# Attention values computed transposed in column quarters, with the softmax sums taken from ScalarE's exponentials

## What was changed

Before, the transposed probabilities are the stationary operand and the values, with a column of ones that gives the sum of the probabilities, the moving one (17 columns a head); the result has queries on the partitions. After, a head's values, padded with zeros to 32 columns, are stationary and its probabilities (128 columns) move; the result has the output elements on the partitions, and a pair of heads shares one quarter of 32 partitions. The sums now come from the accumulator output of ScalarE's exponentials, with the sinks' sums added on VectorE. Their reciprocals are spread to 256 columns on ScalarE, turned by TensorE against the identity, and copied back to SBUF. VectorE multiplies with them ahead of the ranking's places and the norms, instead of behind, and writes the projection's input directly. The transposes of the attention's output and their copy are gone. In the orders of TensorE and ScalarE the ranking, the projection and the steps of tile 5 change places.

```diff
+        v_pad = sb("v_pad", [P, 2 * V_HALF])
+        v_own = v_pad[:].rearrange("p (u x) -> p u x", u=2)[:, :, 0:CH * PAIR_STEP]\
+            .rearrange("p u (m y) -> p u m y", y=PAIR_STEP)[:, :, :, 0:DH]
...
                     last = act.activation(p_win[:, h, :], bank[4 + g % 2][:, i * P:(i + 1) * P], ACT.Exp, scale=SCALE,
-                                          bias=less_max[:, h:h + 1])
+                                          bias=less_max[:, h:h + 1], accum_out=den[:, h:h + 1])
...
                 act_copy(b, 4)
                 h_copy(b, 4)
+                act.wait_ge(S["at_den"], b + 1)
+                copy(rden_wide[:].rearrange("p (h s) -> p h s", h=H), rden[:].unsqueeze(2).to_broadcast([P, H, DH]))\
+                    .then_inc(S["at_wide"], 1)
+                act.wait_ge(S["at_rd"], b + 1)
+                copy(rden_t[:], bank[6][:, 0:D]).then_inc(S["at_rds"], 1)
                 if b == 0:
                     centre(b, 6)
                 tanh(b, 5)
-                act.wait_ge(S["at_ot"], b + 1)
-                copy(o_t[:].rearrange("p c n -> p (c n)"), bank[6][:, 0:D]).then_inc(S["at_ots"], 1)
+                h_copy(b, 5)
+                act_copy(b, 5)
                 if b + 1 < B:
                     centre(b + 1, 0)
                     centre(b + 1, 1)
-                act_copy(b, 5)
-                h_copy(b, 5)
...
-            def at_values(b, heads):
-                if heads[0] == 0:
-                    wait_apart(pe, S["at_pts"], b * (HG + 1) + HG + 1)
-                    mm(bank[7][:, 0:H * DA], pt_sink[:], sink_v[:, ds(b * (H * DA), H * DA)], start=True, stop=False,
-                       skip_group_check=True)
-                for h in heads:
-                    last = mm(bank[7][:, h * DA:(h + 1) * DA], pt_win[:, h, :], v_aug[:, h, :], start=False,
-                              stop=(h == H - 1), skip_group_check=True)
-                if heads[-1] == H - 1:
-                    last.then_inc(S["at_o"], 1)
-
-            def at_out_t(b):
+            def at_weights_t(b):
+
+                pe.wait_ge(S["at_wide"], b + 1)
+                for c in range(C):
+                    last = mm(bank[6][:, c * P:(c + 1) * P],
+                              rden_wide[:, c * P:(c + 1) * P], ident[:], start=True, stop=True)
+                last.then_inc(S["at_rd"], 1)
+
+            def at_values(b):
+
+                wait_apart(pe, S["at_pts"], b * (HG + 1) + HG + 1)
+                for c in range(C):
+                    mm(bank[7][:, c * P:(c + 1) * P], sink_v[:, ds(b * D + c * P, P)], pt_sink[:], start=(c == 0),
+                       stop=False, skip_group_check=True)
+                for c in range(C):
+                    if c == 1:
+                        at_weights_t(b)
+                    for u in range(2):
+                        for i in range(4):
+                            v_at = u * (V_HALF - DH) + (c * 4 + i) * PAIR_STEP
+                            last = mm(bank[7][32 * i:32 * i + 32, c * P:(c + 1) * P], v_pad[:, v_at:v_at + PAIR_STEP],
+                                      pt_win[:, c * CH + 2 * i + u, :], start=False, stop=(u == 1),
+                                      skip_group_check=True)
+                last.then_inc(S["at_o"], 1)
+
+            def at_project(b):
                 pe.wait_ge(S["at_on"], b + 1)
-                for k in range(C):
-                    last = transpose(bank[6][:, k * P:(k + 1) * P],
-                                     o_n[:].rearrange("q h s -> q (h s)")[:, k * P:(k + 1) * P])
-                last.then_inc(S["at_ot"], 1)
...
                 down(b, 4, b == 0)
-                at_values(b, range(0, H // 2))
+                at_values(b)
                 rank(b * GPB, 0, GROUP, b * TPB + 2)
-                at_values(b, range(H // 2, H))
                 gate_up(b, 5, b == 0)
-                at_out_t(b)
-                act_tr(b, 5, b == 0)
                 at_project(b)
                 tr(b, 5)
+                act_tr(b, 5, b == 0)
                 down(b, 5, b == 0, b * GPB)
...
+            def at_sums(b, at):
+                wait_apart(dve, S["at_exp"], (b + 1) * (HG + 1))
+                at.done(v.tensor_reduce(den_sink[:], p_sink[:], AX.X, ALU.add))
+                at.done(v.tensor_tensor(den[:], den[:], den_sink[:], ALU.add))
+                v.reciprocal(rden[:], den[:]).then_inc(S["at_den"], 1)
+
             def at_normalise(b, at):
+                dve.wait_ge(S["at_rds"], b + 1)
                 dve.wait_ge(S["at_o"], b + 1)
-                ob = bank[7][:, 0:H * DA].rearrange("q (h s) -> q h s", h=H)
-                at.done(v.reciprocal(rden[:], ob[:, :, DH]))
-                v.tensor_tensor(o_n[:], ob[:, :, 0:DH], rden[:].unsqueeze(2).to_broadcast([P, H, DH]), ALU.mult)\
+                v.tensor_tensor(o_t[:].rearrange("p c n -> p (c n)"), bank[7][:, 0:D], rden_t[:], ALU.mult)\
                     .then_inc(S["at_on"], 1)
...
                 activation(b, 4)
+                at_sums(b, at)
                 chosen(b * GPB)
                 add_y(b, 4)
                 h_tile(b, 5, first)
...
                     norm_stats(b, 3, ln)
+                at_normalise(b, at)
                 ranked(b * GPB)
                 placed(b * GPB)
                 if b + 1 < B:
                     at_norm(b + 1, at)
-                    norm_stats(b + 1, 0, ln)
-                at_normalise(b, at)
                 if b == B - 1:
                     early_table(0)
                 activation(b, 5)
+                if b + 1 < B:
+                    norm_stats(b + 1, 0, ln)
                 h_tile(b, 6, first)
```

More of the change, by code:

```diff
@@ L48, in bass_adaln_attention_moe @@
     NB = B * SINKS
-    DA = DH + 1
+    PAIR_STEP = 2 * DH
+    V_HALF = CH * PAIR_STEP + DH
     DX = D + 2
@@ L157, in bass_adaln_attention_moe @@
         sink_kt = sb("sink_kt", [P, C, CH, NB])
-        sink_v = sb("sink_v", [H * SINKS, B * H * DA])
+        sink_v = sb("sink_v", [H * SINKS, B * D])
         sm_m = sb("sm_m", [NB, H])
@@ L172, in bass_adaln_attention_moe @@
         qt = sb("qt", [P, C, P])
-        v_aug = sb("v_aug", [P, H, DA])
+        v_pad = sb("v_pad", [P, 2 * V_HALF])
+        v_own = v_pad[:].rearrange("p (u x) -> p u x", u=2)[:, :, 0:CH * PAIR_STEP]\
+            .rearrange("p u (m y) -> p u m y", y=PAIR_STEP)[:, :, :, 0:DH]
         m_sink = sb("m_sink", [P, H])
@@ L184, in bass_adaln_attention_moe @@
         rden = sb("rden", [P, H])
-        o_n = sb("o_n", [P, H, DH])
+        rden_wide = sb("rden_wide", [P, D])
+        rden_t = sb("rden_t", [P, D])
+        den = sb("den", [P, H])
+        den_sink = sb("den_sink", [P, H])
         o_t = sb("o_t", [P, C, P])
         o_g = sb("o_g", [P, D])
-        sm_q = o_n[:].rearrange("p h s -> p (h s)")[0:NB, :]
+        sm_q = sb("sm_q", [NB, D])[:]
         sm_x1 = o_g[0:NB, :]
@@ L296, in bass_adaln_attention_moe @@
         at_ch at_xn at_xnt at_h at_q at_k at_v at_qs at_ks at_vs at_log at_sub
-        at_exp at_pt at_pts at_o at_on at_ot at_ots at_out at_x
+        at_exp at_pt at_pts at_o at_on at_den at_wide at_rd at_rds at_out at_x
         ln_ch ln_veps ln_rstd x_centred x_scaled h_cent h_ready wsd_ready
@@ L542, in _ @@
                                       compare_op=ALU.not_equal, fill=1.0, base=0, channel_multiplier=1))
-            c.done(pool.memset(v_aug[:], 1.0))
+            c.done(pool.memset(v_pad[:], 0.0))
             pool.wait_ge(S["sm_veps"], 1)
@@ L750, in own_values @@
                 act.wait_ge(S["at_v"], b + 1)
-                copy(v_aug[:, :, 0:DH], bank[6][:, 0:D].rearrange("p (h s) -> p h s", s=DH))\
+                copy(v_own, bank[6][:, 0:D].rearrange("p (m u s) -> p u m s", u=2, s=DH))\
                     .then_inc(S["at_vs"], 1)
@@ L987, in small_values @@
                 pe.wait_ge(S["sm_ptr"], 1)
-                pe.wait_ge(S["sm_vr"], B + 1)
+                pe.wait_ge(S["sm_vr"], B)
                 for b in range(B):
-                    last = mm(bank[3][0:NB, 0:H * DA], sm_pt[:, b, :], sink_v[:, b * H * DA:(b + 1) * H * DA],
-                              start=(b == 0), stop=(b == B - 1))
+                    mm(bank[3][0:NB, 0:D], sm_pt[:, b, :], sink_v[:, b * D:(b + 1) * D], start=(b == 0), stop=False,
+                       skip_group_check=True)
+                for b in range(B):
+                    last = mm(bank[3][0:NB, D:D + H], sm_pt[:, b, :], head_block[:], start=False, stop=(b == B - 1),
+                              skip_group_check=True)
                 last.then_inc(S["sm_ps"], 1)
@@ L1055, in at_out_t @@
-            def at_out_t(b):
-                pe.wait_ge(S["at_on"], b + 1)
-                for k in range(C):
-                    last = transpose(bank[6][:, k * P:(k + 1) * P],
-                                     o_n[:].rearrange("q h s -> q (h s)")[:, k * P:(k + 1) * P])
-                last.then_inc(S["at_ot"], 1)
-            def at_project(b):
-                pe.wait_ge(S["at_ots"], b + 1)
```

(12 more changed lines are left out.)

## The program it belongs to

```python
h = layernorm(x) * (1 + ca) + sa
q, k, v = heads(h @ Wq), heads(h @ Wk), heads(h @ Wv)
ctx_k = concat(k[:4], k[-128:]); ctx_v = concat(v[:4], v[-128:])
logits = (q @ ctx_k.T) * DH ** -0.5
logits = where(cols <= rows + (t_ctx - t), logits, -inf)
w = nan_to_zero(softmax(logits))            # rows that see nothing give 0
x = x + ga * ((w @ ctx_v) @ Wo)
h = layernorm(x) * (1 + cb) + sb
x = x + gb * (shared_expert(h) + top2_of_16_experts(h))
```

## Where the time went without the edit

| | |
|---|---|
| median of 3 runs | 343.21 us (342.62 to 344.9) |
| the profiled execution | 341.12 us, span 339.3 us |
| granted TensorE clock, mean | 0.914 |
| TensorE matmul busy | 275.7 us (81%) |
| VectorE busy | 232.8 us (69%) |
| ScalarE busy | 164.0 us (48%) |
| GpSimd busy | 205.7 us (61%) |
| chain that ended last | PE 35%, DVE 25%, DMA 12%, issue 10%, POOL 9%, ACT 5% |

### Profiler output for the unedited kernel

How to read it: one execution, slowest core, us unless ns; L and a number is a source line. 1 busy time by engine, 2 the same in 40 slices (tenths; PEclk the granted TensorE clock), 3 DMA queues, 4 the chain that set the end, 5 groups by cost and what they waited for, 6 DMA issues and landing times.

```text
span 339.3 us, 6292 instructions
## 1 busy us (share of the span) xinstructions
PE 275.7 (81%) x1665; PEld 215.3 (63%) x1666; DVE 232.8 (69%) x899; ACT 164.0 (48%) x518; POOL 205.7 (61%) x254
## 2 busy tenths in 40 slices
PE   3997889897989888997986979899999998974000
PEld 3274467564867466665854869799999887853000
DVE  0367577997869966997799835654455776865880
ACT  3142562258335572268323536465656765755440
POOL 3604106837775587637756756566666677875871
PEclk9997995999879997899989979999999999998555
DMA  7929101115616247911246963455557788849794
GB/s 276 332 104 361 40 2 47 64 38 164 200 51 189 85 149 260 274 43 64 78 139 209 260 207 116 153 162 181 170 175 225 221 271 256 252 132 319 271 362 151
DMA packets 41438, 59.80 MB, mean 176 GB/s; under 512 B 5092, under 2 KB 29880, under 8 KB 41404
## 3 DMA queue, kind: packets, MB, share of 16 engines
q1 hardware_dynamic: 34312, 39.91, 40.1%
q0 software_dynamic: 6528, 17.90, 14.9%
q10 hardware_dynamic: 564, 1.59, 1.3%
HBM read 33.57 MB, written 25.80 MB: 175 GB/s over the span
## 4 chain that ended last, share of the span: by engine, by line
PE 35%; DVE 25%; DMA 12%; issue 10%; POOL 9%; ACT 5%; SPq 1%; DVEq 0%; POOLq 0%; ACTq 0%
POOL ys L646 8%; PE bank L1225 7%; PE bank L890 5%; PE bank L1083 5%; PE bank L1050 5%; DMA ys<-pt_win,row_i 4%; PE bank L1235 3%; DMA p_win<-slots 3%; PE bank L1027 3%; DVE st L1341 2%; DVE h_sb L1367 2%; PE bank L1103 2%; ACT pt_win L674 2%; PE bank L933 2%; DVE xs L1389 2%
## 5 line engine op out<-in xcount | busy, mean ns | idle before, releaser
L646 POOL DMA_INDIRECT ys<-pt_win,row_i x72 | 71.6, 994 | 40.3 <-issue 27.2
L593 POOL DMA_INDIRECT slots<-h_sb,slot_i x64 | 63.6, 994 | 30.9 <-DVE slot_i L1438 15.5
L1225 PE MATMUL bank<-ht,w_now 128*128 128x128 f32 x576 | 77.3, 278 | 2.4 <-ACT ht L674 1.9
L1225 PEld LDWEIGHTS bank<-ht,w_now 128*128 128x128 f32 x576 | 71.2, 194 | 3.0 <-ACT ht L674 2.1
L1736 DVE TENSOR_TENSOR act_t<-bank,sg 128x128 f32<-128x128 f32 x72 | 20.9, 290 | 43.2 <-ACT sg L841 42.5
L674 ACT ACTIVATE pt_win<-bank 128x256 f32<-128x256 f32 (+1 forms) x88 | 37.3, 423 | 23.6 <-PE bank L1235 12.8
L674 ACT ACTIVATE ht<-bank 128x256 f32<-128x256 f32 x104 | 39.7, 382 | 18.5 <-PE bank L890 17.1
L1083 PE MATMUL bank<-w_route,ht 128*128 128x272 f32 x128 | 40.8, 445 | 5.0 <-ACT ht L674 2.5
L1235 PE MATMUL bank<-w_dn,act_t 128*128 x144 | 43.8, 386 | 1.2 <-DVE act_t L1736 1.2
L890 PE MATMUL bank<-ident,p_win 128*128 128x128 f32 x198 | 35.8, 276 | 6.1 <-DMA p_win<-slots 4.1
L890 PEld LDWEIGHTS bank<-ident,p_win 128*128 128x128 f32 x198 | 25.8, 141 | 20.8 <-DMA p_win<-slots 7.6
(11 more groups left out here) (260 smaller groups left out, 493.5 us busy)
## 6 DMA issues: line engine op xcount, KB each, us to landing
p_win<-slots SPq DMA_DIRECT2D x67, 129.0 KB, 2.4
slots<-pads SPq DMA_DIRECT2D x28, 129.0 KB
xs<-in_L_attn_x_dram SPq DMA_DIRECT2D x3, 1024.0 KB
wmod_sb<-ys SPq DMA_DIRECT2D x12, 256.0 KB, 4.4
w_gu<-ys SPq DMA_DIRECT2D x10, 256.0 KB, 2.8
mod_bc<-mod_rows_out SPq DMA_DIRECT2D x4, 512.0 KB, 5.7
w_dn<-in_L_ffn_w_down_dram SPq DMA_DIRECT2D x1, 2048.0 KB, 11.6
h_sb<-ys SPq DMA_DIRECT2D x8, 256.0 KB
```

The lines of the kernel that those rows point to most:

```text
L593: pool.indirect_dma_start(out=slots, out_offset=bass.IndirectOffsetOnAxis(ap=slot_i[:, k, j:j + 1], axis=0), in_=h_sb[:, j, :], in_offset= ...
L646: pool.indirect_dma_start(out=ys, out_offset=bass.IndirectOffsetOnAxis(ap=row_i[:, col:col + 1], axis=0), in_=y_sb[:, k, :], in_offset=Non ...
L1225: last = mm(bank[2 + k % 2][:, half * P:(half + 1) * P], w_now[:, k % 2, c, half * M:(half + 1) * M], ht[:, k, c, :], start=(c == 0), stop ...
```

## Timing with the edit

Change in run time: +2.3%.

| | before | after |
|---|---|---|
| median | 343.23 us (10 runs) | 350.01 us (10 runs, 348.83 to 352.84) |
| ratio to before | | 1.0228, 95% interval 1.0184 to 1.0272 |
| span of the profiled execution | 339.3 us | 347.5 us |
| TensorE matmul busy | 275.7 us | 270.7 us |
| ScalarE busy | 164.0 us | 170.3 us |

The change is slower by 2.3%, with an interval from 1.8 to 2.7%. These are lines of the page after: the engines' busy times, and groups with busy time, mean ns of one, and idle time before them with its releaser.

A forecast was written before the change was run, and what follows sets the result against it. The prediction took VectorE's wait for the projection at the residual add, about 2 us a batch, to bound the gain: 343.2 - 7 (four batches) + 0.5 (accumulator) gives 336.7, forecast as 337 us, range 330.5 to 342.5 us.

The forecast's parts named there:

- the gain is bounded by its wait: At VectorE's residual add after the projection: the projection starts roughly 3 us earlier, but the gain is at most about 2 us.
- the sum of 7 us net: Attention of the last tile in each of four batches: net gain 1.7 us a batch, 7 us for four.
- partly in slack: VectorE's added reduction, add and early reciprocal: some 0.5 us, partly in slack, while the late reciprocal goes.
- 0.5 us in all: Accumulator on ScalarE's 64 exponentials: 0.1 us a batch allowed on the chain, 0.5 us in all.
- the way to the other side: Strongest way to a slower kernel: accumulating exponentials 0.15 us longer, sixteen a batch on the chain, quarters not overlapping; about 349 us.
- column quarters that do not overlap: Values on TensorE: quarters one behind another take 4.3 us for sixteen heads, against about 3.8 before; overlapping, perhaps 2 us.

## Afterwards

### Why the prediction was wrong

I had forecast 337 us, 1.8% faster; the kernel took 350.01 us, 2.3% slower.

**The main cause.** VectorE could not use the earlier projection, since its next steps wait for two reciprocal square roots (the "roots" of the next normalisations) on GpSimd. GpSimd works in a fixed order, and the roots stand there behind scatters, which write token rows to their slots and need the places that VectorE computes; the change made these later. With the first root moved between the scatters the kernel took 1.013 of the time before instead of 1.0228, with the second moved ahead of two multiplications as well 1.0019 (each against the kernel before on the same chip). These two moves take back all of the loss. The second cause is the accumulator, 1.2 points; the two causes together are more than the loss, because the rest of the change gains 1.0%. The trace shows the first in the third batch. Before:

```profile
128.01 0.23 DVE L1426 TENSOR_TENSOR place<-bank,expert_row 128x64 f32<-128x64 f32 x1 [0.15 <-PE bank L1117]
...
134.22 0.58 POOL L551 TENSOR_TENSOR at_rs<-at_rs,minus_half 128x1 f32<-128x1 f32 x1
...
136.38 0.81 DVE L1289 TENSOR_SCALAR at_xn_sb<-xs,at_mv,at_rs 128x256 f32<-128x256 f32 x1
...
137.84 0.41 DVE L1389 TENSOR_TENSOR xs<-xs,bank 128x256 f32<-128x256 f32 x1
...
138.40 0.67 PE L1103 MATMUL bank<-wsd_gated,act_t 128*128 128x256 f32 x2
...
140.11 0.38 PE L890 MATMUL bank<-ident,at_xn_sb 128*128 128x128 f32 x2
```

After:

```profile
136.36 0.21 DVE L1448 TENSOR_TENSOR place<-bank,expert_row 128x64 f32<-128x64 f32 x1
...
142.77 0.58 POOL L557 TENSOR_TENSOR at_rs<-at_rs,minus_half 128x1 f32<-128x1 f32 x1
...
143.38 0.80 DVE L1306 TENSOR_SCALAR at_xn_sb<-xs,at_mv,at_rs 128x256 f32<-128x256 f32 x1 [1.95 <-POOL at_rs L557]
...
145.40 1.19 PE L1122 MATMUL bank<-wsd_gated,act_t 128*128 128x256 f32 x2 [4.26 <-DVE xs L1411]
...
148.41 0.63 PE L899 MATMUL bank<-ident,at_xn_sb 128*128 128x128 f32 x2
```

Before, the root (L551) was done at 134.80 and VectorE asked for it at 136.38, when the residual add was over: it was hidden behind the late projection. After the change the add was over at 141.44 and the root began at 142.77. Moved early, the wait vanished and that for tile 7's root appeared, 6.3 us in three batches; with that one moved early too, 2.2 us of it was left. In the trace of the kernel before, VectorE waits for neither root in these batches (once 0.3 us during the setup), so the same moves should do little there; that was not tried.

**How an eaten gain became a loss.** The wait alone only ate the gain. Counted from the copy of the sinks' probabilities to SBUF, which is the last step before the values, VectorE's next normalisation (`at_xn_sb`) began at 11.8, 11.6 and 11.5 us in the three batches before and at 11.2, 11.7 and 11.7 after. But from there to its transposes on TensorE it took 3.6, 3.6 and 3.7 us before and 5.1, 5.0 and 5.0 after. In the third batch both kernels start tile 6's down projection (L1103, L1122) 0.56 us after the start of the add that frees its bank; from it to these transposes are 1.71 us before and 3.01 after. The granted clock over that stretch after is 0.50, behind the 4.26 us in which TensorE stood empty; the gate matmuls in it take 2.02 us for 1.09. That is about the 1.3 us which the batch loses behind the sinks' copy.

**The traces by stage say it more sharply than the times.** These are the stretches of each trace from the first exponentials of the first batch to the last scatter of the first stage, and in the second stage from the first to the last expert matmul, where all kernels have the same instructions:

| kernel | first stage | against before | expert matmuls |
|---|---|---|---|
| before | 154.6 us | | 123.0 us |
| after | 162.2 us | +7.6 | 122.4 us |
| first root moved | 157.5 us | +2.9 | 125.4 us |
| no accumulator | 158.8 us | +4.2 | 126.1 us |
| both roots moved | 155.2 us | +0.6 | 122.6 us |
| both roots moved, no accumulator | 152.5 us | -2.1 | 125.7 us |
| before, with the accumulator | 163.6 us | +9.0 | 123.9 us |

Each row is one execution; the kernel with the first root moved and no accumulator is left out, since its traced execution was the slowest of its ten. In the first stage the first root is worth 4.7 us of the 7.6 and both 7.1. The expert matmuls vary by up to 3.7 us between executions, for a reason that stays open; that blurs the small differences between whole times.

**The step that failed first: "the gain is bounded by its wait".** The prediction let VectorE's own work up to the residual add stand and took its wait there for the projection, 2.1 us, as the bound of the gain. The wait did go. What was left out is the other engine that this stretch of VectorE feeds and awaits: places, then four scatters of some 1.3 us each with the gaps, then the root. From place to root is 6.2 us before and 6.4 after. A fixed delay on a third engine became the limit as soon as the projection was not.

**The bound was also read in one batch and counted four times.** The trace before has that wait as 1.27, 0.64, 2.06 us and nothing in the four batches, 4.0 us in all, and not the 8 that the sum of 7 us net rests on. So by its own rule the sum was too high by about half, with every root ready in time. (The period, put at about 36 us, is 38; nothing hangs on that.)

**The places came later.** Counted from the copy of the sinks' probabilities, the places begin 3.1 us later before and 4.7 us later after, in the second and third batches. VectorE first does the sums and the reciprocal (132.37 to 133.06), and normalises ahead of the places, which was the point of the order. The prediction called the sums "partly in slack"; at that place there was none, because the places are the start of GpSimd's chain. The other half of the delay, 0.8 us, comes with the accumulator: with both roots moved the places begin 4.7 to 4.8 us behind the copy with it and 3.9 without. One reason shows in the traces. With the accumulator, in the new order, VectorE's mask of the chosen experts meets one of GpSimd's multiplications:

```profile
133.45 0.68 DVE L1427 TENSOR_TENSOR mask_b<-hot 128x64 bf16<-128x64 f32 x1
...
133.96 0.76 POOL L605 TENSOR_TENSOR scaled<-scaled,mod_bc 128x256 f32<-128x256 f32 x1
134.06 0.69 DVE L1430 COPY h_sb<-token 128x4 f32<-128x4 f32 x1
```

Elsewhere the mask takes 0.19 to 0.23 us and the copy behind it 0.16 to 0.21, with a scatter beside them or nothing. In the nine cases of all traces where such a multiplication falls beside the two, the mask takes 0.63 to 1.19 us, and whichever of the two runs at the multiplication's end is itself done within 0.1 us of it. The nine are batches 2 to 4 of the three kernels that have the new order and the accumulator.

**The accumulator was mis-sized.** The prediction allowed 0.5 us in all. It costs about 4 us: without it the changed kernel went from 1.0228 of the time before to 1.0104, and from 1.0019 to 0.9896 with both roots moved. In the kernel before, the accumulator alone made 1.0235. These are its records after (ns min/median/max):

```profile
L723 ACT ACTIVATE p_win<-bank,less_max x64: 358/402/477, 38.2 to 169.5; 128x128 f32<-128x128 f32 x64
L723 ACT ACTIVATION_READ_ACCUMULATOR p_win<-bank,less_max x64: 192/242/317, 38.4 to 169.8; 128x1 f32 x64
```

Each exponential gets a read of its own behind it, which overlaps the next exponential:

```profile
120.24 0.37 ACT L723 ACTIVATE p_win<-bank,less_max 128x128 f32<-128x128 f32 x1 [0.89 <-DVE less_max L1332]
120.50 0.19 ACT L723 ACTIVATION_READ_ACCUMULATOR p_win<-bank,less_max 128x1 f32 x1
120.60 0.36 ACT L723 ACTIVATE p_win<-bank,less_max 128x128 f32<-128x128 f32 x1
```

Exponentials in a row start 0.34 to 0.36 us apart, for 0.26 before: 0.09 us each and not 0.24. For 64 that is 5 us of ScalarE, as the page has it (22.9 us for 17.9), and 2.7 us of it lies between the first exponentials and the sinks' copy (1.1 us in the first batch, 0.5 in each of the others). What turns this into 4 us of the kernel, and 8 us in the kernel before, is not all shown. A part in the changed kernel is the lengthened mask and copy above. A part in the kernel before is the clock: with the accumulator there, the stretch at half clock lasted at least 7.7 us for 6.3 and took in eight heads' values, which ran 3.6 us instead of 1.9.

**What was named as the way to the other side** was the accumulator at 2.4 us a batch together with column quarters that do not overlap, 349 us. The time is near it by luck. The accumulator costs about 1 us a batch, and the quarters do overlap: sixteen heads take 1.3 us of matmuls and not 4.3. The Trainium skill, "TensorE: Matmul & The Clock Gate", Part 3, says that small matmuls whose outputs lie in different groups of 32 partitions overlap, and gives 2.38 times for three of them with 512 moving columns. The traces agree in kind: 0.64 us for 16 matmul records is 40 ns each, against 134 ns of an expert matmul record (77.3 us for 576) with the same 128 moving columns, 3.3 times for four quarters. No run here has the narrow weights without the overlap.

**The clock.** Half speed was not new: it was granted for 6.3 us before, around the projection. After, the projection runs at full clock (1.03 us for 2.07), and after TensorE's idle 4.3 us the half speed falls on tile 7's gate matmuls and the next batch's first transposes instead, where both lie on the chain. The low clock was moved, not saved, and what it cost there is the 1.3 us a batch above.

**What stays open.** The first exponentials of the first batch come 1.56 us later after the change. The kernel before with the accumulator, which has the same instructions up to there as the kernel before, shows 1.2 us of it; TensorE's granted clock from 33.0 to 35.4 us was 1.00 before, 0.75 in that kernel and 0.57 after the change. So at most a small part of it can be laid to the change, the more so as the other kernels' traces have them 1.1 to 3.2 us later. And 1.0% faster for the rest of the change is less than the 2% that the prediction counted for it; by the waits at the add, half of that was never there; VectorE's 0.7 us of sums and a last wait of up to 1.2 us for the second root are the places to look, but no run took them away.

### What to carry to other kernels

- When a wait is to be removed from an engine with a fixed order, list the next waits of that engine and when each of their sources was ready before. The smallest slack among these bounds the gain, here 1.6 us for a root on a third engine, and it is used up at once if the source itself moves later. Read each such wait in every batch, not in one.
- A short operation that others wait for should not stand in a queue behind long ones that need the same late input. Here moving two roots of 0.55 us ahead was worth 2.1%.
- An accumulator output is an instruction for each call: price it by the pitch of the calls that have it (here 0.09 us), and try it alone in the old kernel first.
- Compare stretches of the traces that the edit can reach, and not whole times alone: here a stage with the same instructions varied by 3.7 us.

### What the runs showed of the hardware

Four float32 matmuls into four groups of 32 PSUM partitions ran at 40 ns a record, and their weight loads of 32 columns at 24 ns (16 in 0.38 us), where loads of 128 columns took 116 ns (16 in 1.86 us). The read of ScalarE's accumulator stands as a record of 192 to 317 ns but lengthened the pitch of the exponentials only by about 90 ns, from 0.26 to 0.35 us. A VectorE add of 128x64 took 0.63 to 1.19 us for 0.23 in the nine cases where a GpSimd multiplication fell beside it or the next copy, and never beside a scatter alone. And the same accumulator cost 1.2% in one order of work and 2.35% in another.
